# Attention applied to rows of x before Wv: sixteen K=112 products in place of V, and Wv on off-diagonal tiles beside H

### What does this kernel compute?

```python
# x: (1024, 64, 14, 64) float32
def _L0_conv_ref(x, w_c, Wq, bq, Wk, bk, Wv, bv, ln_g, ln_b):
    q = jnp.einsum('bcqd,ed->bcqe', x, Wq) + bq
    k = jnp.einsum('bcqd,ed->bcqe', x, Wk) + bk
    v = jnp.einsum('bcqd,ed->bcqe', x, Wv) + bv
    energy = jnp.einsum('bcqd,bckd->bcqk', q, k)
    energy1 = jnp.einsum('al,bclv->bcav', w_c, energy)
    mu = jnp.mean(energy1, axis=-1, keepdims=True)
    var = jnp.mean(jnp.square(energy1 - mu), axis=-1, keepdims=True)
    energy1 = (energy1 - mu) * jax.lax.rsqrt(var + LN_EPS) * ln_g + ln_b
    att = jax.nn.softmax(energy1 / EMB ** 0.5, axis=-1)
    return jnp.einsum('bcal,bclv->bcav', att, v)

# _gn: group norm, 32 groups of 2 features over one batch's 64 x 14 rows
return x + _L0_conv_ref(_gn(x), ...)
```

### What was edited?

V is no longer made. Rows of x come from memory a second time, as blocks of four slots (112 rows) on partitions, and the attention of four slots is laid out as a block of 112 by 112. Sixteen products with K=112 a pair give Z, x with the attention applied, with the two batches on each other's partitions. ScalarE copies Z out, and a step later Wv, scaled for the other batch's partitions, is applied to it in four products with K=64 on the two off-diagonal 64x64 tiles, issued alternately with four products of H on the diagonal tiles. The columns of x lose their padding from 56 to 64, the result is one VectorE instruction in place of two, and the group moments are also made for the exchanged partitions.

```diff
-O_LAG = 7
+Z_LAG = 7
+O_LAG = 8
...
+            def load_rows(q):
+                k = q % XS_SLOTS
+                after(sp, z_mm, q - XS_SLOTS + 1)
+                sp.dma_start(xs[0:2 * DATA, k].rearrange("p b i e -> p (b i e)"),
+                             x_rows[q]).then_inc(xs_loaded[k], DMA)
...
             def move_attention(u):
                 k = u % BD_SLOTS
                 sp.wait_ge(att_t_ready, u + 1)
-                after(sp, o_mm, UNIT * (u - BD_SLOTS + 1))
+                after(sp, z_mm, UNIT * (u - BD_SLOTS + 1))
                 for c in range(2):
                     for b in range(SETS):
                         for j in range(2):
-                            rows, to = FOUR * c + QUAD * b, FOUR * c + ROWS * j
-                            sp.dma_start(att_bd[to:to + ROWS, k, b, j].rearrange("p u i w -> p (u i w)"),
+                            rows, to = FOUR * c + QUAD * b, ROWS * (2 * c + j)
+                            sp.dma_start(att_bd[to:to + ROWS, k, b, 2 * c + j].rearrange("p u i w -> p (u i w)"),
...
             for q in STEPS:
                 o, u = q - O_LAG, (q - STATS_LEAD) // UNIT
+                if q - Z_LAG + XS_SLOTS - 1 >= XS_SLOTS - 1 and has(q - Z_LAG + XS_SLOTS - 1):
+                    load_rows(q - Z_LAG + XS_SLOTS - 1)
                 if has(o):
                     store(o)
                     if has(o + X_SLOTS):
...
-            def v_out(q):
-                act.wait_ge(v_mm, SETS * (q + 1))
-                after(act, o_mm, q - V_SLOTS + 1)
-                nc.scalar.activation(vs[0:V_ROWS, q % V_SLOTS].rearrange("p b i e -> p b (i e)"), ps_v[0:V_ROWS],
-                                     ACT.Copy).then_inc(vs_ready, 1)
...
+            def z_out(q):
+                act.wait_ge(z_mm, q + 1)
+                after(act, o_mm, SETS * (q - 1))
+                nc.scalar.activation(zt[:, q % 2], ps_z[:, :, 0:HALF], ACT.Copy).then_inc(zt_ready, 1)
...
             def result(q):
                 k = q % B_SLOTS
-                dve.wait_ge(o_mm, q + 1)
+                dve.wait_ge(o_mm, SETS * (q + 1))
                 after(dve, stored[q % RES_SLOTS], fills(q - RES_SLOTS, RES_SLOTS))
...
+                nc.vector.scalar_tensor_tensor(
+                    out=res[:, q % RES_SLOTS].rearrange("p (y w) -> p y w", y=SIDES),
+                    in0=ps_o[:, :, 0:HALF], scalar=o_bias[:, k:k + 1],
+                    in1=columns(q).rearrange("p (y w) -> p y w", y=SIDES),
+                    op0=ALU.add, op1=ALU.add).then_inc(res_ready, 1)
...
-            def outputs(q):
+            def attended(q):
                 u = q // UNIT
                 pe.wait_ge(att_moved[u % BD_SLOTS], moves(u))
-                pe.wait_ge(vs_ready, q + 1)
-                after(pe, res_ready, 2 * q)
+                pe.wait_ge(xs_loaded[q % XS_SLOTS], fills(q, XS_SLOTS))
+                after(pe, zt_ready, q)
                 for i in range(BLOCKS):
...
+                    at = i % (BLOCKS // 2) * 2 * DATA
+                    for b in range(SETS):
+                        z = nc.tensor.matmul(ps_z[other(b), i // (BLOCKS // 2), at:at + 2 * DATA],
+                                             xs[0:2 * DATA, q % XS_SLOTS, b, i],
+                                             att_bd[0:2 * DATA, u % BD_SLOTS, b, :, q % UNIT, i, 0:ROWS],
+                                             start=True, stop=True)
+                z.then_inc(z_mm, 1)
...
-                for j in range(SIDES):
-                    h = nc.tensor.matmul(ps_h[:, j, 0:HALF], wts[:, q % W_SLOTS, 0:P], data_columns(q, j),
-                                         start=True, stop=True)
-                h.then_inc(h_mm, 1)
...
+            def h_columns(q, b, j):
+                h = nc.tensor.matmul(ps_h[batch(b), j, 0:HALF], a_wts[batch(b), q % W_SLOTS],
+                                     columns(q, HALF * j, HALF)[batch(b)], start=True, stop=True)
...
+            def outputs(q, b, c):
+                o = nc.tensor.matmul(ps_o[batch(b), c, 0:HALF], v_wts[other(b), q % W_SLOTS],
+                                     zt[other(b), q % 2, c], start=True, stop=True)
...
             for q in STEPS:
                 u = q // UNIT - 1
-                if has(q):
-                    v_rows(q)
+                if has(q - Z_LAG):
+                    attended(q - Z_LAG)
+                if has(q + 1):
+                    wait_for_h(q + 1)
                 if has(q - O_LAG):
-                    outputs(q - O_LAG)
+                    wait_for_outputs(q - O_LAG)
+                for j in range(SIDES):
+                    for b in range(SETS):
+                        if has(q + 1):
+                            h_columns(q + 1, b, j)
+                        if has(q - O_LAG):
+                            outputs(q - O_LAG, b, j)
...
-                if has(q + 1):
-                    h_columns(q + 1)
                 if has(q):
                     energies(q)
```

More of the change, by code:

```diff
@@ L22 @@
 FOUR = 64
+OWN, OTHER = 0, 1
 X_SLOTS = 16
-V_SLOTS = 8
+XS_SLOTS = 4
 W_SLOTS = 4
@@ L37, with conv_preact_kernel @@
 LN_EPS = 1e-5
-def conv_preact_kernel(nc, x_t, consts, out_t, SEQ, EMB):
+def conv_preact_kernel(nc, x_t, x_rows, consts, out_t, SEQ, EMB):
     NP, _, COLS = x_t.shape
-    GROUPS = COLS // FOUR
     ROWS = PAIR * SEQ
     DATA = 2 * ROWS
+    GROUPS = COLS // DATA
     HALF = GROUPS // 2 * DATA
@@ L75, in conv_preact_kernel @@
         part = {name: const[0:rows, at:at + n] for name, (at, rows, n) in layout.items()}
-        aw = sb("aw", [P, P + EMB])
+        aw = sb("aw", [P, 2, EMB])
+        a_bd = sb("a_bd", [P, P])
         w_col = sb("w_col", [P, 1])
@@ L80, in conv_preact_kernel @@
         half_all = part["half"].rearrange("p (n s) -> p n s", s=PAIR)
-        minus_half = sb("minus_half", [P, GN_PAIRS])
+        minus_half = sb("minus_half", [P, 2, GN_PAIRS])
         three = sb("three", [P, NB])
@@ L86, in conv_preact_kernel @@
         res = sb("res", [P, RES_SLOTS, 2 * HALF])
-        wts = sb("wts", [P, W_SLOTS, P + EMB])
+        xs = sb("xs", [P, XS_SLOTS, SETS, BLOCKS, EMB])
+        a_wts = sb("a_wts", [P, W_SLOTS, EMB])
+        v_wts = sb("v_wts", [P, W_SLOTS, EMB])
+        zt = sb("zt", [P, 2, 2, HALF])
         hbd = sb("hbd", [P, 2, 2 * GROUPS, SETS, QUAD])
-        vs = sb("vs", [P, V_SLOTS, SETS, BLOCKS, EMB])
         stats = sb("stats", [P, 2, SIDES, 6])
         moments = sb("moments", [P, 2, GN_PAIRS, 2])
[L93 to L98, removed]
+        gnsq = sb("gnsq", [P, 2, GN_PAIRS])
+        gvar = sb("gvar", [P, 2, GN_PAIRS])
+        gve = sb("gve", [P, 2, GN_PAIRS])
+        gneg = sb("gneg", [P, 2, B_SLOTS])
+        gscale = sb("gscale", [P, 2, B_SLOTS])
         gshift = sb("gshift", [P, B_SLOTS])
@@ L123, in conv_preact_kernel @@
         att_t = sb("att_t", [P, 2, 2, UNIT, BLOCKS, QUAD])
-        att_bd = sb("att_bd", [P, BD_SLOTS, SETS, 2, UNIT, BLOCKS, QUAD])
+        att_bd = sb("att_bd", [P, BD_SLOTS, SETS, 4, UNIT, BLOCKS, QUAD])
         ps_h = psum("ps_h", [P, SIDES, 512])
-        ps_v = psum("ps_v", [P, SETS, BLOCKS * EMB])
+        ps_z = psum("ps_z", [P, 2, 512])
         ps_e = psum("ps_e", [P, 512])
@@ L132, in conv_preact_kernel @@
         at_small = NB * SEQ
-        group_moments = ps_m[:, at_small:at_small + 2 * GN_PAIRS].rearrange("p (n t) -> p n t", t=2)
-        at_bias = at_small + 2 * GN_PAIRS
+        at_bias = at_small + 4 * GN_PAIRS
+        group_moments = ps_m[:, at_small:at_bias].rearrange("p (o n t) -> p o n t", o=2, t=2)
         h_sums = ps_m[:, at_bias:at_bias + GN_PAIRS]
@@ L147, in conv_preact_kernel @@
         aggr_ready = sem("aggr_ready")
-        mean_sq_ready = sem("mean_sq_ready")
+        square_ready = sem("square_ready")
+        xs_loaded = [sem(f"xs_loaded{k}") for k in range(XS_SLOTS)]
         gm_mm = sem("gm_mm")
@@ L155, in conv_preact_kernel @@
         gshift_ready = sem("gshift_ready")
-        wts_ready = sem("wts_ready")
+        a_wts_ready = sem("a_wts_ready")
+        v_wts_ready = sem("v_wts_ready")
         bias_mm = sem("bias_mm")
@@ L160, in conv_preact_kernel @@
         h_mm = sem("h_mm")
-        v_mm = sem("v_mm")
+        z_mm = sem("z_mm")
+        zt_ready = sem("zt_ready")
         hbd_ready = sem("hbd_ready")
-        vs_ready = sem("vs_ready")
         e_mm = sem("e_mm")
@@ L191, in conv_preact_kernel @@
         CLEARED = 9
-        WEIGHTS = 2 + SETS
+        WEIGHTS = 3 + SETS
         MOVES = 2 * SETS * 2
@@ L217, in columns, with other @@
             return xt[:, q % X_SLOTS, at:at + n]
-        def data_columns(q, j):
-            return columns(q, j * COLS // 2, COLS // 2).rearrange("p (g w) -> p g w", w=FOUR)[:, :, 0:DATA]
         def batch(b):
             return slice(EMB * b, EMB * b + EMB)
+        def other(b):
+            return batch(SETS - 1 - b)
         STEPS = range(-STATS_LEAD, NP + O_LAG)
@@ L252, in _ @@
                 load(q)
+            for q in range(XS_SLOTS - 1):
+                load_rows(q)
```

(108 more changed lines are left out.)

17 lines of the change are left out of this document (7 added, 10 removed).

### What does the profiler show before the change?

One profiled execution on the slowest core, in us unless ns is written; L12 is line 12 of the kernel. 1 busy time (PEld: TensorE's weight loads), 2 busy tenths in 40 slices (PEclk: granted clock), 3 DMA queues, 4 the chain that ended last, 5 costly groups with the idle time before them and its releaser, 6 DMA issues.

```text
span 552.9 us, 25306 instructions; the slowest of 8 cores (543.4 to 552.9 us)
## 1 busy us (share of the span) xinstructions
PE 507.1 (92%) x10888; PEld 402.7 (73%) x10888; DVE 316.7 (57%) x711; ACT 322.2 (58%) x545; POOL 270.9 (49%) x428
## 2 busy tenths in 40 slices
PE   1899997999999999999999999999999999999422
PEld 1677776778877788777877788877887778877322
DVE  7334474555666655665566566665567666455541
ACT  1567765566666676666766667666666667664100
POOL 3315644554545555544544555554454555554510
PEclk9999998899999999999999999999999999999655
DMA  7920154355653555544555455544554432222333
GB/s 230 334 76 2 36 149 136 124 152 157 178 173 121 171 167 170 167 142 146 178 177 157 130 170 176 165 150 147 161 179 148 162 113 96 92 95 99 101 113 121
DMA packets 29438, 79.63 MB, mean 144 GB/s; under 512 B 5648, under 2 KB 5648, under 8 KB 29328
## 3 DMA queue, kind: packets, MB, share of 16 engines
q1 hardware_dynamic: 29184, 77.62, 44.7%
q10 hardware_dynamic: 144, 0.41, 0.3%
HBM read 33.96 MB, written 29.36 MB: 115 GB/s over the span
## 4 chain that ended last, share of the span: by engine, by line
PE 89%; issue 2%; SPq 2%; DVE 1%; POOL 1%; DMA 1%; DVEq 0%; POOLq 0%
PE ps_e L675 21%; PE ps_v L612 21%; PE ps_h L664 18%; PE ps_o L627 13%; PE ps_m L654 10%; SPq L247 2%; PE ps_m L646 2%; PE ps_m L639 2%; PE ps_m L647 1%; PE ps_m L640 1%; DVE res L535 1%; DMA att_bd<-att_t 1%; POOL att L312 1%; POOL cg L304 0%; DVE esum L495 0%
## 5 line engine op out<-in xcount | busy, mean ns | idle before, releaser
L372 ACT ACTIVATE hbd<-ps_h,h_bias,gscale 64x896 f32<-64x896 f32 x128 | 139.6, 1091 | 60.5 <-PE ps_h L664 58.8
L535 DVE SCALAR_TENSOR_TENSOR res<-ps_o,o_bias,xt 128x448 f32<-128x448 f32 x128 | 81.5, 678 | 149.8 <-PE ps_o L627 149.8
L675 PEld LDWEIGHTS ps_e<-xt,hbd 128*60 128x60 f32 x4096 | 117.8, 135 | 41.1 <-issue 41.1
L675 PE MATMUL ps_e<-xt,hbd 128*60 128x32 f32 x4096 | 124.9, 220 | 0.0
L612 PE MATMUL ps_v<-wts,xt 64*120 64x64 f32 x2048 | 121.7, 269 | 0.0
L612 PEld LDWEIGHTS ps_v<-wts,xt 64*120 64x120 f32 x2048 | 112.9, 182 | 3.9 <-issue 1.3
L304 POOL TENSOR_TENSOR cg<-cent,g_all 128x448 f32<-128x448 f32 x32 | 36.5, 1142 | 159.4 <-DVE cent L501 159.4
L664 PE MATMUL ps_h<-xt,wts 128*128 128x448 f32 x256 | 111.3, 558 | 0.0
L627 PE MATMUL ps_o<-att_bd,vs 56*64 56x56 f32 x4096 | 80.8, 231 | 27.7 <-DMA att_bd<-att_t 12.4
L627 PEld LDWEIGHTS ps_o<-att_bd,vs 56*64 56x64 f32 x4096 | 71.9, 144 | 33.5 <-DMA att_bd<-att_t 17.3
L381 ACT ACTIVATE vs<-ps_v 120x1024 f32<-120x1024 f32 x64 | 65.6, 1024 | 24.0 <-PE ps_v L612 24.0
(11 more groups left out here) (57 smaller groups left out, 441.4 us busy)
## 6 DMA issues: line engine op xcount, KB each, us to landing
xt<-in_x_t SPq DMA_DIRECT2D x64, 512.0 KB, 5.0
out_t<-res SPq DMA_DIRECT2D x64, 448.0 KB, 2.9
att_bd<-att_t SPq DMA_DIRECT2D x256, 56.0 KB
const<-in_consts ACTq DMA_DIRECT2D x1, 399.0 KB, 7.0
```

Source lines behind the costliest of these rows:

```text
L372: nc.scalar.activation(hbd[batch(b), q % 2, :, b, 0:ROWS].rearrange("p (y h) w -> p y h w", y=SIDES), ps_h[batch(b), :, 0:HALF].rearrange( ...
L535: nc.vector.scalar_tensor_tensor(out=res[:, q % RES_SLOTS].rearrange("p (i c w) -> p i c w", c=2, w=DATA)[:, :, c], in0=ps_o[:, c, 0:HALF] ...
L675: e = nc.tensor.matmul(ps_e[FOUR * c:FOUR * c + TALL, m * WIDE:(m + 1) * WIDE], hbd[:, q % 2, 2 * g + j].rearrange("p b w -> p (b w)")[:, ...
```

### What were the times without the change?

| | before |
|---|---|
| median of three runs | 557.35 us |
| the profiled execution's own time | 554.74 us |
| its span, slowest core | 552.9 us |
| TensorE busy (matmul) | 507.1 us, 92% |
| ScalarE busy | 322.2 us, 58% |
| VectorE busy | 316.7 us, 57% |
| GpSimd busy | 270.9 us, 49% |
| queue of loads, stores and moves, share of 16 DMA engines | 44.7% |
| granted TensorE clock, 100 to 500 us | 1.00 |
| granted TensorE clock, 500 to 553 us | 0.62 |

### Faster or slower?

Slower: a run takes 8.1% more time than it did.

| | before | after |
|---|---|---|
| median of the runs, side by side | 562.23 us | 603.05 us |
| ratio, 95% interval | | 1.081 [1.068, 1.093] |
| span of the slowest core in the profile | 552.9 us | 601.3 us |
| TensorE instructions | 10888 | 7560 |
| granted TensorE clock, 80 to 500 us | 0.99 | 0.91 |

The chip executes one and the same kernel now in a faster, now in a slower state, and the ratio compares the faster runs alone (555.86 and 557.35 us before; 598.30, 602.93 and 603.18 us after), so it is not the quotient of the two medians.

The account below looks back on a forecast made before the run. TensorE bounds the kernel before; afterwards a loop through the attention's moves takes 15.4 us a unit, as now. Delays to 15.7 add 10 us over 32 units, the drain about 8: 575 us expected, between 538 and 625.

Parts of the forecast that it names:

- the loop: Around the attention: attended products, H with Wv, result, transpose, move issues and landing follow in turn, 15.4 us a unit.
- TensorE would save work: On TensorE: V and the outputs go, cheaper products come; 12.6 us a unit of two pairs in place of 15.4.
- the saving turns into a wait for the moves: On TensorE, ahead of the attended products: the 2.8 us saved a unit become waiting for the attention's moves.
- the landing of 2.2 us: End of the attention's moves: the last lands 2.2 us after eight issues of 6.83 us, within a sum of 12.3.
- The row loads: On the queue that issues the moves: 0.45 MB more a pair; with less parallel tiles, about 15.7 us a unit.
- slower by over 2%: Whole kernel: the outcome given the largest chance, 0.52, against 0.28 for within 2% and 0.2 for faster.
- VectorE transposes only after the result of its step: In VectorE's order: the attention's transpose waits for the result, itself behind attended products and H with Wv, 1.55 us each.
- 10 us more for 32 of them: Over 32 units: row loads and tiles less parallel than hoped add 0.3 us to each, 10 us in all.
- one more step of lag in the drain: At the kernel's end: the drain has one step of lag more, about 8 us.

### Why was the prediction right: the loop; and where it was too low: the clock and the ends?

**The main cause of the slowdown is a wait that the change makes out of its own saving.** The attended products, which give x with the attention applied, stand first in a step of TensorE, and they need the eight DMAs, the moves, that lay out a unit's attention. Those moves are issued only after a result whose products stand, in TensorE's order, behind the preceding unit's attended products and beside H. That round takes 14.6 us where TensorE's work on a unit takes 13.0, so TensorE waits once a unit, 77.6 us in all. Over 26 units the mean unit grew from 15.66 to 16.53 us, although TensorE's work on it fell by about 2.4 us: 2.1 us of it are now the wait, and the remaining 1.4 us mostly products at a lower clock. Shown by the run that changed only the lags (one step later, one more slot for x): the wait was all but gone and the kernel took 522.1 us in place of 603.1, a ratio of 0.942 to the kernel before. Leaving out 60 of the 64 extra row loads gave 603.3 us, so it is not their traffic.

**That TensorE would save work was right: about 2.4 us a unit, for 2.8 forecast.** I had put a unit's work at 12.6 us in place of 15.4, with products two and four at a time. At full clock H and Wv on their four tiles took 1.66 us for 16 instructions (261.75 to 263.41 us), for 1.5 to 1.6 forecast; the attended products took 1.67 to 1.75 us for 1.5 forecast. In a run in which TensorE made 1.77 us of products that nobody reads ahead of each wait, its work without them was 13.0 us. The Trainium skill, "TensorEngine Tiling (Array Packing)", section "Key Properties", says that different tiles can load weights and multiply in parallel; the trace agrees, with four instructions of 448 columns started within 0.02 us of each other and the next four 0.37 to 0.43 us later.

**That the saving turns into a wait for the moves was right; the size of the loop was not.** I had summed the round to 15.4 us and put 15.7 for delays. At full clock it took 14.6 us (378.75 to 393.35 us). The term that was mis-sized is the moves: I had put the landing of 2.2 us behind all eight issues, 6.83 us. In the drain of the kernel before, from whose chain the landing came, the issues run from 535.34 to 541.67 us:

```profile
535.34 6.33 SPq L247 DMA_DIRECT2D att_bd<-att_t  x8
```

The chain counts the landing from 540.92, the start of the last issue, so 0.75 us was counted twice. Without it the same sum gives 14.7 us, close to the 14.6 measured: products 1.75, H with Wv 1.66, 3.28 to the first issue, 5.59 to the start of the last, 2.28 to the landing and 0.04 to the products. The row loads, which I had named as a delay, cost nothing.

**That the kernel came out slower by over 2%, as forecast, is in part luck.** With 0.75 us less a unit the forecast's own sum would have given about 551 us (an estimate: 575 less 32 x 0.75), level with the kernel before. What made the kernel slower than before is the loop together with two things that the prediction lacked, the clock and most of the ends.

**Where the loop closes was only half of it.** The prediction's step was that "VectorE transposes only after the result of its step". With the transpose alone put ahead, the kernel took 590.5 us: the store of that result stands ahead of the moves on the same in-order queue and holds them. With the moves put ahead of that store and of the load behind it too, it took 533.8 us. The sum did not suffer, because both ways are nearly equally long: a unit took 16.0 us by way of the store, for 16.5.

**The step that failed is that the wait was priced as idle time alone, with the clock at full.** The prediction said that "TensorE's 2.8 us turn into a wait for the moves". After most of these waits, of 1.5 to 3.3 us in the steady part, the granted clock fell from 1.00 to as low as 0.5 over the attended products, which then took up to 3.26 us in place of 1.75, and over part of H with Wv. These stand in the loop, so their slowness lengthens the very round that causes the wait. In the unit from 274.88 us this made 1.6 us, beside a unit after whose wait the clock stayed up. Filling part of the wait with products that nobody reads kept the clock at 1.00 and gave 575.1 us in place of 603.1, with a unit of 15.5 us in place of 16.5. That this is the 575 us forecast is a coincidence: its units are level with the 15.7 of the kernel before, where I had put 10 us more for 32 of them, and its excess over that kernel is 12.0 us at the start and 12.2 at the end, where I had put 8. The Trainium skill, "TensorE: Matmul & The Clock Gate", section "HAM oscillation — how this bites in real kernels", describes a kernel that waits for a DMA in every tile and starts every next tile cold; the trace agrees in kind, with a clock of 1.00 ahead of the wait and 0.58 in the 2.8 us after it; most waits here, of 1.5 to 3.3 us, are shorter than the one it draws.

**The ends were under-priced.** I had put 8 us for one more step of lag in the drain. The last six units and the drain cost 16.2 us. TensorE waited no longer there than before (21.9 us against 24.1); the round sets the pace in both drains, and it grew from 11.6 us (531.55 to 543.16) to 16.1 (569.40 to 585.46). At half clock it now holds attended products of 3.25 us and Wv's of 3.23 us, where it held outputs of 2.0 us. I had nothing for the start, which cost 9.5 us. V used to occupy TensorE from the first steps; the attended products begin seven steps later, and meanwhile TensorE waits three times, 6.4 us in all, for ScalarE to copy H out, as it did not before, and the clock falls. The windows of the changed kernel, TensorE's busy time first and its clock third from the end:

```profile
30.00:40.00 10.00, 10.00 (x86) 5.81 (x82) 1.59 (x6) 3.35 (x5) 1.47 (x3) 0.51 0.31 82
...
50.00:60.00 10.00, 10.00 (x75) 5.56 (x72) 1.83 (x4) 2.62 (x5) 3.30 (x5) 0.50 0.01 2
```

The same windows of the kernel before, in which TensorE ran two to two and a half times the instructions at the full clock:

```profile
30.00:40.00 10.00, 10.00 (x175) 7.43 (x173) 3.77 (x10) 6.36 (x10) 2.16 (x4) 1.00 0.05 17
...
50.00:60.00 10.00, 10.00 (x190) 7.88 (x188) 6.00 (x16) 7.85 (x14) 6.65 (x11) 1.00 0.05 13
```

Together, in the spans: 9.5 at the start, 22.7 in 26 units and 16.2 at the end are the 48.4 us between 552.9 and 601.3. What the clock costs in the drain apart from the loop was not measured by itself, and that V's absence causes the low clock of the start is argued from these windows, not shown by a run.

### What carries over to other kernels?

When work is taken off the engine that bounds a kernel, look for the round trip that had just enough slack under it. Here it had under 3 us a unit (15.4 less 12.7, the rows of before with the last issue counted once); 2.4 us went with the work saved, and 2.3 us with the products that the round gained (3.4 in place of 1.1). Follow such a round through every in-order program it passes, the DMA queue's too: a store ahead of a move binds the move to whatever the store waits for. A step more of lag, paid in buffers, can be worth more than the arithmetic saved (81 us here), and a wait of TensorE should be priced with the slower products that follow it.

### What was not expected of the hardware?

- After waits of nearly one length TensorE's granted clock fell in some units and not in others: 1.53 us (378.75) was followed by products of 1.75 us, 1.52 us (407.96) by 2.83 us.
- Making TensorE do more, 1.77 us of unread products a unit, shortened the kernel by 28 us.
- The energies gained little from 28 columns in place of 32: from their first instruction to that of the next group it took 1.78 us in place of 1.88, 5% for 12.5% fewer columns.
- The issues of the eight moves, 28 partitions and 56 KB each, took about 0.75 us apiece on the queue with or without 27 MB of other loads on it. Eight of them held the queue for 6.3 us at the least and for up to 7.6, with the loads and without.
